# Norm rows turned before the last addition, taps spread among residuals, guard banks swapped, a query and key product moved up

## What was changed

The constant CUT goes from 13 to 11: 11 taps stay in the round of their tile and 5 go to the next, one of them between the first two applications of the first norm and the first normalisation, one on each side of the last residual addition, one between the first maxima and one behind the variance. The turn of the first norm's rows on VectorE stands ahead of the last addition, and the spread products wait for their own addition each. The two guard products of chunks 2 and 3 swap their pairs of banks, with the waits that go by them. The first query and key product of the next tile stands ahead of the last value product. The second application of the second norm stands between two pairs of maxima.

```diff
--- before.py
+++ after.py
@@ -43,7 +43,7 @@
 HALF_TAPS = 2 * len(TAPS)
 
 HALF_BANK = BANK // 2
-CUT = 13
+CUT = 11
 MAX_UNIT = 64.0
 ACC_LAST_ROW, ACC_SEAM = TILES, TILES + 1
 COLS = 10
@@ -218,7 +218,7 @@
         m_bank = s_bank
 
         def guard_bank(k, hp):
-            return s_bank if k >= 2 and hp else g_bank
+            return s_bank if k >= 2 and hp == 0 else g_bank
 
         qk_banks = (s_bank, o_bank, s_bank, o_bank)
         v_banks = (stat_bank, stat_bank, stat_bank, proj_bank)
@@ -512,6 +512,8 @@
                     pe.wait_ge(S["squared"], NORM_READ["mean2", g - 1, 2 * k - 3])
                 elif g and k:
                     pe.wait_ge(S["o_step"], 3 * OCTS * g - 2)
+                elif g:
+                    pe.wait_ge(S["exp_done"], 16 * g - 2)
                 elif k >= 2:
                     pe.wait_ge(S["q_ready"], 2 * k - 2)
                     pe.wait_ge(S["k_ready"], k - 1)
@@ -546,10 +548,8 @@
                 pe.wait_ge(S["q_ready"], 8 * g + 2 * k + 2)
                 pe.wait_ge(S["k_ready"], 4 * g + k + 1)
                 for s in range(2):
-                    if (k, hp) == (2, 1):
-                        pe.wait_ge(S["q_ready"], 8 * g + 6)
-                    elif n:
-                        pe.wait_ge(S["guard_max"], 16 * g + n + s - (3 if k == 3 else 1))
+                    if n and (k, hp) != (2, 0):
+                        pe.wait_ge(S["guard_max"], 16 * g + n + s - (3 if k >= 2 else 1))
                     mm(ps[:, bank + s, :], ident_bf[:], bias_g[:, hp:hp + 1, :].broadcast_to([128, 8, 64]),
                        start=True, stop=False, skip_group_check=True)
                 for w8 in range(8):
@@ -635,6 +635,8 @@
 
                 def spread(*ks):
                     for k in ks if more else ():
+                        if T and k < 2:
+                            pe.wait_ge(S["f_ready"], 4 * T - 1 + k)
                         norm_spread("scale1", T + 1, k)
 
                 if T == 0:
@@ -645,7 +647,6 @@
                     norm_centre("mean1", 1, 1, lambda k: x_chunk(1, k))
                 scores(T, 1)
                 if T:
-                    pe.wait_ge(S["f_ready"], 4 * T)
                     spread(0, 1)
                     values(0)
                     scores(T, 2)
@@ -661,10 +662,11 @@
                 scores(T, 3)
                 values(2)
                 project(1)
+                if more:
+                    project_qk(T + 1, 0)
                 values(3)
                 project(2)
                 if more:
-                    project_qk(T + 1, 0)
                     project_v(T + 1, 0)
                     project_qk(T + 1, 1)
                 project(3)
@@ -686,7 +688,7 @@
                             pe.wait_ge(S["k_ready"], 4 * (T + 2))
                             pe.wait_ge(S["q_ready"], 8 * (T + 2))
                         elif j == 2 and T < LAST:
-                            pe.wait_ge(S["guard_max"], 16 * (T + 2))
+                            pe.wait_ge(S["guard_max"], 16 * (T + 1) + 14)
                         elif j == 0:
                             pe.wait_ge(S["squared"], NORM_READ["mean2", T, NCH - 1])
                         mm(ps[:, f_banks[j], :], w_1[h, 128 * hc:128 * hc + 128], z2[h, BANK * k:BANK * k + BANK],
@@ -761,7 +763,7 @@
                 norm_spread("scale2", T, 3)
                 if ahead:
                     pe.wait_ge(S["x_loaded"], 16 * T + 48)
-                    pe.wait_ge(S["guard_max"], 16 * g + 14)
+                    pe.wait_ge(S["guard_max"], 16 * g + 16)
                     norm_centre("mean1", T + 2, 0, lambda k: x_chunk(T + 2, k))
                 up(T, 1)
                 if more:
@@ -1266,6 +1268,7 @@
 
                 if T:
                     next_z(0, 1)
+                    late_taps(CUT, CUT + 1)
                     normalise(0)
                     next_z(2, 3)
                 else:
@@ -1281,14 +1284,16 @@
                 residual(T, 1)
                 normalise(3)
                 residual(T, 2)
+                late_taps(CUT + 1, CUT + 2)
                 residual(T, 3)
                 dve.wait_ge(S["x1_ready"], 4 * T + 4)
+                late_taps(CUT + 2, CUT + 3)
                 next_max(0, 0, 1)
-                late_taps(CUT, CUT + 1)
+                late_taps(CUT + 3, CUT + 4)
                 next_max(0, 2, 3)
                 next_max(1, 0, 1)
                 variance(second_norm(T), proj_bank)
-                late_taps(CUT + 1, HALF_TAPS)
+                late_taps(CUT + 4, HALF_TAPS)
                 next_max(1, 2, 3)
                 next_max(2, 0, 1)
                 next_max(2, 2, 3)
@@ -1302,8 +1307,8 @@
                 split_rstd()
                 apply2(0)
                 next_max(3, 0, 1)
+                apply2(1)
                 next_max(3, 2, 3)
-                apply2(1)
                 last_halves(4, 6)
                 apply2(2)
                 apply2(3)
@@ -1323,12 +1328,12 @@
                     add_after(1, 6)
                     taps(6, 9)
                     add_after(2, 9)
-                    taps(9, 12)
-                    add_after(3, 12)
+                    taps(9, 10)
                     if T + 1 < LAST:
                         dve.wait_ge(S["rstd_ready"], T + 3)
                         turn_rstd(first_norm(T + 2), 0)
-                    taps(12, CUT)
+                    add_after(3, 10)
+                    taps(10, CUT)
                 else:
 
                     for k, (first, end) in enumerate(((9, 9), (9, 12), (12, 16), (16, 16))):
```

## What the kernel has to compute

```python
xn = _layernorm(x_hw, norm1_g, norm1_b)            # the first norm
win = ...                                          # 8 x 8 windows
q, k, v = qkv[0], qkv[1], qkv[2]                   # win @ qkv_w + qkv_b, 4 heads of 16
attn = jax.nn.softmax(einsum(q, k) * scale + bias[None], axis=-1)
out = einsum(attn, v) @ proj_w + proj_b
x_hw = x_hw + out                                  # the residual
xn = _layernorm(x_hw, norm2_g, norm2_b)            # the second norm
ffn = gelu(xn @ ffn_w1 + ffn_b1) @ ffn_w2 + ffn_w2_b
xc = depthwise 3x3 convolution of x_hw + dw_b      # nine taps; the centre tap is ScalarE's
x_hw = x_hw + ffn + xc
```

## Where the time went without the edit

| | before |
|---|---|
| median of 3 runs | 1343.65 us (1342.61 to 1343.89) |
| profiled execution, its own time | 1342.78 us |
| span of its slowest core (core 6) | 1341.0 us |
| spans of the cores | 1334.5 to 1341.0 us |
| mean granted clock of TensorE, by core | 0.950 to 0.957 |
| TensorE busy | 1100.5 us (82%) |
| VectorE busy | 997.3 us (74%) |
| ScalarE busy | 787.0 us (59%) |
| GpSimd busy | 264.2 us (20%) |
| chain of waits, by engine | VectorE 42%, TensorE 36%, ScalarE 6%, issue 5% |

### One profiled run, no edit

How to read it: one execution, slowest core, us unless ns; L and a number is a source line. 1 busy time by engine, 2 the same in 40 slices (tenths; PEclk the granted TensorE clock), 3 DMA queues, 4 the chain that set the end, 5 groups by cost and what they waited for, 6 DMA issues and landing times.

```text
span 1341.0 us, 38426 instructions; the slowest of 8 cores (1334.5 to 1341.0 us)
## 1 busy us (share of the span) xinstructions
PE 1100.5 (82%) x16908; PEld 539.5 (40%) x16954; DVE 997.3 (74%) x1447; ACT 787.0 (59%) x1218; POOL 264.2 (20%) x135
## 2 busy tenths in 40 slices
PE   1477998989899989898989898989898989358863
PEld 1234353535353535353534444444444444123321
DVE  5235778787887878787878787878787878586742
ACT  0243747575757565757576666666666766235664
POOL 0201303131312113131313131313131310100000
PEclk9778999999999999999999999999999999778996
DMA  3000000101001010101010101010101000369896
GB/s 87 1 3 28 10 29 8 44 20 38 30 34 34 34 33 35 33 35 33 35 33 34 34 32 35 19 49 6 61 3 65 3 34 3 106 149 191 261 272 156
DMA packets 47753, 72.06 MB, mean 54 GB/s; under 512 B 8924, under 2 KB 43364, under 8 KB 43620
## 3 DMA queue, kind: packets, MB, share of 16 engines
q1 hardware_dynamic: 43900, 52.67, 14.7%
q10 hardware_dynamic: 3688, 16.93, 3.1%
HBM read 34.84 MB, written 33.62 MB: 51 GB/s over the span
## 4 chain that ended last, share of the span: by engine, by line
DVE 42%; PE 36%; ACT 6%; issue 5%; SPq 5%; DMA 2%; ACTq 1%; POOL 1%; another core or an unknown queue 1%; DVEq 0%; POOLq 0%
DVE mx L1108 11%; DVE f L1126 9%; DVE rows_in L1126 9%; PE ps L619 7%; PE ps L692 4%; SPq L366 4%; PE ps L480 3%; PE ps L598 3%; PE ps L634 3%; PE ps L585 2%; PE ps L705 2%; ACT rows_in L837 2%; PE ps L553 2%; DVE rstd_rows L1093 2%; DVE z L1226 2%
## 5 line engine op out<-in xcount | busy, mean ns | idle before, releaser
L405 POOL TENSOR_TENSOR rstd<-var,half_neg 128x32 f32<-128x32 f32 x32 | 201.2, 6288 | 860.0 <-DVE var L1087 860.0
L898 ACT ACTIVATE rows_in<-ps 128x512 f32<-128x512 f32 x256 | 132.2, 603 | 149.4 <-PE ps L598 149.3
L1108 DVE TENSOR_REDUCE mx<-ps 128x8 bf16<-128x512 f32 x256 | 161.4, 682 | 66.0 <-PE ps L559 66.0
L947 ACT ACTIVATE rows_in<-ps,hidden 128x512 f32<-128x512 f32 x256 | 156.7, 687 | 83.9 <-PE ps L692 83.9
L837 ACT ACTIVATE rows_in<-ps,vecs,qmask 128x512 f32<-128x512 f32 x128 | 99.5, 777 | 128.8 <-PE ps L522 128.0
L1126 DVE SCALAR_TENSOR_TENSOR f<-x,channels,f 128x1024 f32<-128x1024 f32 x128 | 162.9, 1280 | 12.3 <-ACT f L921 4.9
L1126 DVE SCALAR_TENSOR_TENSOR rows_in<-rows_in,channels 128x1024 f32<-128x1024 f32 x128 | 163.9, 1280 | 8.3 <-issue 0.2
L692 PE MATMUL ps<-z,w 64*128 64x512 f32 x512 | 137.6, 648 | 26.1 <-DVE mx L1108 17.3
L619 PE MATMUL ps<-rows_in,v 128*64 128x64 f32 x4096 | 133.5, 223 | 7.7 <-DVE z L1226 6.2
L619 PEld LDWEIGHTS ps<-rows_in,v 128*64 128x64 f32 x4096 | 125.1, 138 | 34.5 <-issue 30.5
L1226 DVE STREAM_TRANSPOSE z<-ps 128x1024 f32<-128x1024 f32 x64 | 79.6, 1244 | 65.2 <-PE ps L619 65.2
(11 more groups left out here) (193 smaller groups left out, 1517.3 us busy)
## 6 DMA issues: line engine op xcount, KB each, us to landing
rows_out<-in_x SPq DMA_DIRECT2D x16, 1024.0 KB, 5.3
out<-rows_out SPq DMA_DIRECT2D x56, 192.0 KB
rows_in<-y_scratch SPq DMA_DIRECT2D x10, 1024.0 KB, 10.7
y_scratch<-f ACTq DMA_DIRECT2D x8, 1024.0 KB, 4.4
y_scratch<-rows_in ACTq DMA_DIRECT2D x7, 1024.0 KB, 4.1
rows_in<-y_scratch SPq DMA_DIRECT2D x3, 896.0 KB, 12.8
rows_in<-y_scratch SPq DMA_DIRECT2D x3, 768.0 KB, 15.5
max_rows<-mx_t SPq DMA_DIRECT2D x128, 4.0 KB, 1.7
```

The lines of the kernel that those rows point to most:

```text
L405: return tt(rstd[:], var[:], half_neg[:], ALU.pow).then_inc(S[signal], 1)
L898: actf(prob[:, o % 2, b, :], ps[:, s_bank + b, :], ACT.Exp).then_inc(S["exp_done"], 1)
L947: actf(hid[:, k % 2, j, :], ps[:, f_banks[j], :], ACT.Gelu, bias=b_1[:, j // 2:j // 2 + 1]).then_inc(S["gelu_done"], 1)
L1108: V.tensor_reduce(mx[:].rearrange("p (a c) -> p a c", c=32)[:, 2 * (j % 2):2 * (j % 2) + 2, c0:c0 + 4], ps[:, guard_bank(k, j // 2) + j % ...
```

## Expected

The prediction saw a repeating chain through all engines, no single saturated one; 1.4 + 0.4 + 0.9 = 2.7 us a round, 38 us in 14 rounds, cut to 32 us, gave 1312 us, range 1297 to 1331.

## On the chip

New time over old: 0.9607, so faster.

The changed kernel takes 1290.11 us (median of 4 runs, 1289.81 to 1290.69) against 1343.13 us for the kernel before in the same comparison. The ratio is 0.9607, with a 95% interval of 0.9590 to 0.9624: 53.0 us less.

A forecast was written before the change was run, and what follows sets the result against it.

The forecast's parts named there:

- The turn: First norm's rows on VectorE: standing two taps and an addition earlier, it lets the value products start 1.4 us earlier.
- The taps: Tap moved between the first norm's normalised rows and first normalisation: fits the time the value products run, no gain counted.
- The early product: Query and key product ahead of the last value product: fills a TensorE hole, delays that value product some 0.6 us.
- The guard stage and the up product: Second norm: GpSimd's power ends last, so only about 0.4 us counts; up product waits for two maxima, 0.9 us less.
- The sum: Whole kernel: 1.4 + 0.4 + 0.9 = 2.7 us a round, in 14 rounds 38 us, lowered to 32 us.
- chains that I can't see: Allowance on the whole kernel's gain for unseen chains: 38 us cut to 32 us, giving 1312 us.
- The other side: Residual path: taps (1.3 us each) and delayed value product cost 1 us a round net, about 1358 us; slower 0.05.

## Looking back

### Why the direction was right and the size too small

The main cause: VectorE no longer keeps TensorE waiting at two places of every round, where it waited 1.78 us for the turn of the norm's rows and 1.26 us for four maxima; both waits are gone. A steady round fell from 68.13 to 64.80 us, with all engines busy as long as before. Runs with single parts put back or taken alone share these 3.33 us out, all at the full clock. The first stretch of a round runs from the first norm's power on GpSimd to the second norm's (46.02 us before, 44.11 after), the second from there to the next first norm's power (22.11 and 20.69 us):

| part | predicted, us a round | measured, us a round | from |
|---|---|---|---|
| turn behind 10 taps instead of 12 and an addition | 1.4 | 1.31 | this part alone on the kernel before: 46.02 to 44.71 |
| two taps moved into the next round | none (said to fit) | 0.39 | all taps put back: 44.11 to 44.50 |
| early query and key product | none (said to fill a hole) | 0.21 | put back: 44.11 to 44.33; with turn and taps undone and the banks kept: 46.02 to 45.82 |
| swapped guard banks with the earlier application, and one tap less behind the variance | 0.4 + 0.9 | 1.42 | the whole second stretch: 22.11 to 20.69 |
| sum | 2.7 | 3.33 | |

**The turn.** The prediction said that an earlier turn of the norm's rows would let the value products start 1.4 us earlier. Right: 2.09 us between the end of the scores and the value products became 0.47 us, 1.6 us at that spot, and the part alone is worth 1.31 us a round. What makes it early enough is the two taps no longer ahead of it. With the turn put behind the last addition again, and still only ten taps ahead, a round took the same 44.12 and 20.68 us: the place against the addition, which the prediction counted in, is worth nothing here.

**The taps.** The prediction took the moved taps only to fit, with no gain. With all 13 put back in their round the first normalisation starts 1.2 us later and a round loses 0.39 us. Most of the delay was slack.

**The early product.** The prediction had the first query and key product fill a hole of TensorE and delay the last value product by 0.6 us, no more. The delay is right (the value product starts 2.08 us behind the start of the output projection ahead of it, 1.52 us before), but the product also gives ScalarE something to evict earlier: with the product put back ScalarE was idle for 5.98 us before the queries, TensorE waited 0.38 us for the values again, and the round lost 0.22 us.

**The guard stage and the up product.** The prediction said that GpSimd's power ends last once the guard stage is quicker, so 0.4 us there, and 0.9 us at the up product, whose maxima are two instead of four. Both mechanisms are right: from the power to the start of the up product a round takes 9.52 instead of 9.99 us (0.47), and from there to the end of the stretch 11.17 instead of 12.12 us (0.95). The wait that the prediction saw the swapped bank remove was 0.65 us in the trace, not about 0.8, but as the power ends last its size doesn't count. With the banks and the application put back, and the moved taps kept, the stretch took 21.65 us, 0.96 more; with all taps put back and the banks kept it stayed at 20.69 us. In both of these runs the power was 9.52 us ahead of the up product, so the 0.47 us there come from either edit. The banks and the application alone bring all 1.42 us and the tap alone 0.46 us of the same time, and the two don't add up, as the prediction had it when it capped them by the power.

**The sum.** This is the step that failed. The prediction put two terms at nothing, the taps moved into the next round and the early product; they measured 0.39 and 0.21 us, nearly the whole 0.63 us by which 2.7 fell short of 3.33 us (the turn was 0.09 us less than said, the second stretch 0.12 us more). It then multiplied by 14 rounds, 38 us, and took 6 us off "for chains that I can't see". The measured difference is 53.0 us. Of the 21 us from 32 to 53, the allowance is 6 us; the 0.63 us in each of 13 rounds are 8 us; the stretch after the last first-norm power, which holds most of two rounds, gave 5.8 us where one round's 2.7 were counted, 3 us; single longer rounds and the end of the span give 3.4 us (1.7 + 2.2, less 0.5 at the start), and 0.5 us is the difference between the medians and the spans. The allowance had no row behind it, and no run showed a loss that would answer to it.

**The other side.** The way to a slower kernel, taps and a delayed value product on the residual path for 1 us a round net, did not come up. In the traces the last residual addition ends 1.4 us earlier against the scores' end (24.13 us behind it before, 22.74 us after), with both taps around it.

One thing was missing from the prediction altogether. With the guard banks and the second application put back the kernel took 1337.05 us, 47 us more than with them, and only about 13 of these (0.96 us in 14 rounds) are waiting. On core 0, whose span grew by 42.9 us, the granted clock of TensorE fell to half for about 7 us in 11 of 13 steady rounds, and the second stretch took about 24.1 instead of 21.65 us: 27 us in all. Ahead of the fall, in the round looked at, TensorE had waited 1.16 us, worked 0.59 us, waited 0.56 us and worked 0.9 us; a third wait, of 1.19 us, came after it. The Trainium skill, in "TensorE: Matmul & The Clock Gate", section "HAM oscillation — how this bites in real kernels", describes a kernel in which TensorE waits 3 to 5 us for a DMA in every pass of a loop and starts every pass at the low clock. This run agrees that the loss comes back round after round, but no wait ahead of the fall was longer than 1.16 us. The changed kernel has the up product in one piece and loses the clock in single rounds only (0.9 us in one of 13 on its slowest core, 21.59 instead of 20.69 us). The kernel before has similar holes (0.83, 0.56 and 1.26 us) and in its profiled execution lost the clock in 2 of 13 steady rounds on its slowest core (second stretches of 22.67 and 23.70 instead of 22.11 us), so little of the measured 53 us is clock. The kernel before with the early turn alone, on another chip, has such holes too (0.62, 0.56 and 1.26 us): it lost the clock in 10 of 13 rounds on one core and took 1349.55 us at best, where the kernel before took 1351.3 us at best on that chip, though a round at the full clock was 1.31 us shorter. Why some kernels and rounds with these waits keep the clock and others don't stays open.

### What to carry to other kernels

When a chain runs through several engines, take the late work of one engine that nobody waits for, here two convolution taps, out from in front of the one short instruction that another engine waits for; its exact place within the slack was then worth nothing. Put back each part by itself before adding gains: two edits that lift the same wait were worth the larger of them (1.42 us), not their sum (1.88 us). And if every term of a sum comes from rows, let the total stand: count the rounds and the ends, and take nothing off for what no row shows.

### What the runs showed of the hardware

- Short waits can cost more than their length. With waits of 1.16 and 0.56 us between TensorE's matmuls, and 0.59 and 0.9 us of work behind them, the granted clock fell from 1.00 to 0.50 (from 2.4 to 1.2 GHz) and stayed there for 6.8 us; four matmuls took 2.08 instead of 1.13 us, and the stretch 2.5 us more. An earlier round of the same run, with the same two waits, kept the clock at 1.00, so that the waits are the cause is likely but not shown.
- The time of the same kernel can differ between chips: the kernel before took 1341.5 to 1343.6 us on one chip and 1351.3 us or more on another, there with mean granted clocks down to 0.917 on single cores in a run of 1355.3 us, where the profiled execution of before had 0.950 to 0.957.
- Stretches at the full clock repeat within 0.03 us between rounds, cores and chips, with single exceptions (44.10 to 44.12 us; 20.68 to 20.71 us), so differences of 0.2 us a round could be read from a trace where the totals could not be compared.
